# Edge layers of a graph network: the picked one-hots laid and multiplied by column block

## The edit

`pick` is laid block by block (j outside, the five picks inside), and one VectorE instruction writes one block for all five picks, comparing the own slots with the constant j; the array of slot numbers (`slot_id`) and its iota go. TensorE takes the picks block by block and hands VectorE each block back (`s_free`); its products of the gathered rows follow after all 25 blocks. VectorE, between the scans of a chunk, writes the one-hots for the chunk two further on, where it wrote those of the next one.

```diff
--- before.py
+++ after.py
@@ -35,7 +35,8 @@
 FIRST_PICK = [sum(Q - f for f in FETCHES[:q]) for q in range(NQ + 1)]
 PICKED = [q * Q + i for q, f in enumerate(FETCHES) for i in range(f, Q)]
 SCANNED = 2 * CH
-LENT = 13125
+SLICES = 20
+LENT = 11525
 BIG = 3.0e38
 MAGIC = 1.5 * 2.0 ** 23
 PAIR = 4096.0
@@ -170,8 +171,7 @@
             return lent[:, lent_used[0] - columns:lent_used[0]]
 
 
-        pick = lent_columns(PICKS * J * P // 2).bitcast(F16).rearrange("p (a j e) -> p a j e", a=PICKS, j=J)
-        slot_id = lent_columns(J * P // 2).bitcast(F16).rearrange("p (j e) -> p j e", j=J)
+        pick = lent_columns(PICKS * J * P // 2).bitcast(F16).rearrange("p (j a e) -> p j a e", a=PICKS, j=J)
         running = lent_columns(CH * D).rearrange("p (t d) -> p t d", d=D)
         own_slot = lent_columns(PICKS * P).bitcast(F16).rearrange("p (z a e) -> p z a e", z=2, a=PICKS)
         src_row = lent_columns(PICKS * P).bitcast(I32)
@@ -270,7 +270,8 @@
         s_part1 = sem("table_high_halves_ready")
         s_parts = sem("parts_ready")
         s_own = sem("own_slots_ready")
-        s_pick = sem("pick_ready")
+        s_pick = sem("pick_slices_ready")
+        s_free = sem("pick_slices_multiplied")
         s_cross = sem("crossing_ready")
         s_cross_d = sem("crossing_stored")
         s_agg = [sem(f"aggregates_found{g}") for g in range(NG)]
@@ -482,7 +483,6 @@
 
             pool.wait_ge(s_lent, 16)
             pool.wait_ge(s_hmm, 2 * J)
-            pool.iota(slot_id, [[1, J], [0, P]], base=0, channel_multiplier=0, allow_small_or_imprecise_dtypes=True)
             pool.iota(first_node, [[0, 1]], base=0, channel_multiplier=-J, allow_small_or_imprecise_dtypes=True)
             pool.tensor_copy(ident16, ident[:, :])
             pool.memset(all_ones, 1.0).then_inc(s_pickc, 1)
@@ -673,15 +673,16 @@
                                 mm = pe.matmul(bank[q][:, i * D:(i + 1) * D], attr[rows, i * P:(i + 1) * P],
                                                wattr[rows, 1, :], start=(i == 0), stop=False)
                         mm.then_inc(s_amul, 1)
+                        for j in range(J):
+                            pe.wait_ge(s_pick, it * (2 * J) + ((n * NCH + z) * J + j + 1))
+                            for a, t in enumerate(PICKED):
+                                q, i = divmod(t, Q)
+                                for k in range(2):
+                                    mm = pe.matmul(bank[q][:, i * D:(i + 1) * D], pick[:, j, a, :], parts[:, j, k, :],
+                                                   start=False, stop=False)
+                            mm.then_inc(s_free, 1)
                         for q in range(NQ):
                             f = FETCHES[q]
-                            for i in range(f, Q):
-                                a = FIRST_PICK[q] + i - f
-                                pe.wait_ge(s_pick, it * (2 * PICKS) + ((n * NCH + z) * PICKS + a + 1))
-                                for j in range(J):
-                                    for k in range(2):
-                                        pe.matmul(bank[q][:, i * D:(i + 1) * D], pick[:, a, j, :], parts[:, j, k, :],
-                                                  start=False, stop=False)
                             pe.wait_ge(s_gat[z][q], it * (16 * f) + 16 * f * (n * (NCH // 2) + 1))
                             for k in range(2):
                                 mm = pe.matmul(bank[q][:, 0:f * D], ident16,
@@ -794,7 +795,7 @@
                             act.wait_ge(s_gat[z][q], it * (16 * f) + 16 * f * (n * (NCH // 2) + 1))
                         index(z, bass.ds(it * (2 * CH) + (z + 2) * CH, CH))
 
-                        act.wait_ge(s_pick, it * (2 * PICKS) + PICKS * (n * NCH + z + 1))
+                        act.wait_ge(s_pick, it * (2 * J) + J * (n * NCH + z + 1))
                         own(z, it * 32 + 16 * (n * NCH + z + 3))
 
             def index(z, columns):
@@ -962,40 +963,50 @@
                     block_step(b).then_inc(s_dep, 1)
                 dve.wait_ge(s_dep, group_done(k, g))
 
-            def one_hots(z, a, first, last):
-
-                return dve.tensor_tensor(
-                    pick[:, a, first:last, :],
-                    own_slot[:, z, a, :].unsqueeze(1).to_broadcast([P, last - first, P]),
-                    slot_id[:, first:last, :], ALU.is_equal)
+            def one_hots(z, j):
+
+                return dve.tensor_scalar(pick[:, j, :, :].rearrange("p a e -> p (a e)"), own_slot[:, z, :, :].rearrange("p a e -> p (a e)"), float(j), None,
+                                         ALU.is_equal).then_inc(s_pick, 1)
+
+            def scan_step(n, it, z, t):
+                q, i = divmod(t, Q)
+                dve.wait_ge(s_scan, it * (2 * CH) + (SCANNED + n * T + z * CH + t))
+                dve.scalar_tensor_tensor(running[:, t, :], running[:, (t - 1) % CH, :],
+                                         reset[:, bass.ds(it * (2 * CH) + z * CH + t, 1)],
+                                         PS[4 * z + q][:, i * D:(i + 1) * D], ALU.add, ALU.max).then_inc(s_scan, 1)
+
+            def chunk(n, it, z, ahead):
+
+
+                slices = range(J) if ahead else []
+                if ahead:
+                    dve.wait_ge(s_own, it * 2 + (n * NCH + z + 3))
+                for t in range(CH):
+                    if t % Q == 0:
+                        q = t // Q
+                        dve.wait_ge(s_msg, it * (2 * NQ) + (n * NCH * NQ + (z + 2) * NQ + q + 1))
+                        if q % 2 == 0:
+
+                            dve.wait_ge(s_run[q // 2], it * 32 + 16 * (n * NCH + z + 1))
+                    scan_step(n, it, z, t)
+                    for j in slices[t * SLICES // CH:(t + 1) * SLICES // CH]:
+                        dve.wait_ge(s_free, it * (2 * J) + ((n * NCH + z + 1) * J + j + 1))
+                        one_hots(z, j)
+                for j in slices[SLICES:]:
+                    dve.wait_ge(s_free, it * (2 * J) + ((n * NCH + z + 1) * J + j + 1))
+                    one_hots(z, j)
 
             def edges(n, finish):
                 v(dve.memset(running[:, CH - 1, :], -BIG))
-                with dve.Fori(0, NCH // 2) as it:
+                dve.wait_ge(s_own, n * NCH + 2)
+                for j in range(J):
+                    dve.wait_ge(s_free, n * NCH * J + j + 1)
+                    one_hots(1, j)
+                with dve.Fori(0, NCH // 2 - 1) as it:
                     for z in range(2):
-                        for q in range(NQ):
-                            dve.wait_ge(s_msg, it * (2 * NQ) + (n * NCH * NQ + (z + 2) * NQ + q + 1))
-                            if q % 2 == 0:
-
-                                dve.wait_ge(s_run[q // 2], it * 32 + 16 * (n * NCH + z + 1))
-                            bank = PS[4 * z + q]
-                            for i in range(Q):
-                                t = q * Q + i
-
-                                dve.wait_ge(s_scan, it * (2 * CH) + (SCANNED + n * T + z * CH + t))
-                                dve.scalar_tensor_tensor(running[:, t, :], running[:, (t - 1) % CH, :],
-                                                         reset[:, bass.ds(it * (2 * CH) + z * CH + t, 1)],
-                                                         bank[:, i * D:(i + 1) * D],
-                                                         ALU.add, ALU.max
-                                                         ).then_inc(s_scan, 1)
-
-                                if q == 0 and i == 0:
-                                    dve.wait_ge(s_own, it * 2 + (n * NCH + z + 2))
-                                k = Q - FETCHES[q]
-                                a, part = FIRST_PICK[q] + i * k // Q, i % (Q // k)
-                                piece = one_hots(1 - z, a, part * J * k // Q, (part + 1) * J * k // Q)
-                                if part == Q // k - 1:
-                                    piece.then_inc(s_pick, 1)
+                        chunk(n, it, z, True)
+                chunk(n, NCH // 2 - 1, 0, n == 0)
+                chunk(n, NCH // 2 - 1, 1, False)
 
                 dve.wait_ge(s_scan, SCANNED + (n + 1) * T)
                 v(dve.memset(carry_scan[:, 0:1], -BIG))
@@ -1277,8 +1288,8 @@
 
 
             dve.wait_ge(s_own, 1)
-            for a in range(PICKS):
-                one_hots(0, a, 0, J).then_inc(s_pick, 1)
+            for j in range(J):
+                one_hots(0, j)
 
             def layer1_middle(g):
                 leaky(group(H, g), g).then_inc(s_din, 1)
```

## The computation

```python
def _egnn_conv(x, src, dst, edge_attr, W_msg, W_edge, W_root, b):
    msg = x[src] @ W_msg + edge_attr @ W_edge
    agg = jax.ops.segment_max(msg, dst, num_segments=x.shape[0])
    agg = jnp.where(jnp.isneginf(agg), 0.0, agg)
    return agg + x @ W_root + b
c1 = leaky_relu(_egnn_conv(X, src, dst, edge_attr, W1_msg, W1_edge, W1_root, b1))
c2 = leaky_relu(_egnn_conv(c1, src, dst, edge_attr, W2_msg, W2_edge, W2_root, b2))
```

## Where the time went without the edit

| | before |
|---|---|
| device time, median of 3 (lowest to highest) | 1506.28 us (1505.63 to 1511.9) |
| the profiled execution: its time, its span | 1508.66 us, 1506.8 us |
| mean granted clock of TensorE | 0.918 |
| PE busy | 1217.7 us (81%) |
| VectorE busy | 1069.6 us (71%) |
| GpSimd busy | 714.3 us (47%) |
| ScalarE busy | 243.9 us (16%) |
| chain of waits: POOL, PE, issue, DVE, DMA | 33%, 29%, 15%, 11%, 9% of the span |

### One profiled run, no edit

The page is one execution under the profiler, slowest core; times in us unless marked ns, Lnnn a source line. Parts: engine busy times, 40 slices in busy tenths (PEclk is TensorE's granted clock), DMA queues, the critical chain, the costliest instruction groups (busy, mean ns, idle before and its releaser), DMA issues.

```text
span 1506.8 us, 49118 instructions
## 1 busy us (share of the span) xinstructions
PE 1217.7 (81%) x20221; PEld 1146.5 (76%) x20221; DVE 1069.6 (71%) x2491; ACT 243.9 (16%) x545; POOL 714.3 (47%) x674
## 2 busy tenths in 40 slices
PE   1089989868989888998479898999899339879898
PEld 0078889658879788888368888888788339879898
DVE  7699735559888988889328888788888684663322
ACT  0477541320000000000130000000000010000201
POOL 4400000037777777777547777777777540000000
PEclk9999989959999999999659999999999769999999
DMA  5300050014444444434223444444443440000000
GB/s 131 102 2 1 10 213 8 30 51 127 129 119 134 118 136 117 136 113 133 60 70 110 119 134 119 134 119 131 123 133 110 140 147 2 2 1 1 1 8 27
DMA packets 58800, 131.88 MB, mean 88 GB/s; under 512 B 16636, under 2 KB 19181, under 8 KB 57709
## 3 DMA queue, kind: packets, MB, share of 16 engines
q1 hardware_dynamic: 36860, 94.01, 18.3%
q0 software_dynamic: 21872, 36.91, 11.7%
HBM read 78.65 MB, written 52.21 MB: 87 GB/s over the span
## 4 chain that ended last, share of the span: by engine, by line
POOL 33%; PE 29%; issue 15%; DVE 11%; DMA 9%; ACT 1%; POOLq 1%; SPq 0%; DVEq 0%; ACTq 0%
POOL HL L442 31%; PE psall L616 17%; DMA HL<-y_d,idx_ring 7%; PE psall L652 4%; DVE X L1165 3%; DVE X L1164 3%; PE psall L683 2%; POOL A L442 2%; PE psall L633 2%; PE psall L547 1%; PE psall L687 1%; DVE G L920 1%; DMA A<-dst_rows,weights 1%; ACT XT L774 1%; PE psall L558 1%
## 5 line engine op out<-in xcount | busy, mean ns | idle before, releaser
L442 POOL DMA_INDIRECT HL<-y_d,idx_ring x572 | 622.1, 1088 | 226.3 <-issue 224.2
L683 PE MATMUL psall<-G,A 128*128 128x96 f16 x13000 | 617.9, 211 | 0.0
L683 PEld LDWEIGHTS psall<-G,A 128*128 128x128 f16 x13000 | 601.4, 101 | 10.9 <-issue 1.2
L967 DVE TENSOR_TENSOR A<-A 128x768 f16<-128x768 f16 (+3 forms) x837 | 566.9, 678 | 0.0
L986 DVE SCALAR_TENSOR_TENSOR A<-A,reset,psall 128x96 f32<-128x96 f32 x832 | 253.3, 304 | 117.8 <-PE psall L687 110.1
L616 PE MATMUL psall<-HL,A 128*128 128x192 f16 x3125 | 268.3, 250 | 56.1 <-DMA A<-lent_d 40.6
L616 PEld LDWEIGHTS psall<-HL,A 128*128 128x128 f16 x3125 | 266.7, 139 | 57.0 <-DMA A<-lent_d 40.9
L951 DVE TENSOR_REDUCE G<-psall 128x96 f32<-128x192 f32 x125 | 43.4, 356 | 163.8 <-PE psall L616 162.8
L687 PE MATMUL psall<-HL,A 128*128 128x288 f16 (+1 forms) x416 | 82.5, 280 | 85.1 <-DMA HL<-y_d,idx_ring 83.1
L801 ACT ACTIVATE idx_ring<-src_i 128x16 int32 (+1 forms) x54 | 11.5, 215 | 758.3 <-DMA HL<-y_d,idx_ring 758.3
L687 PEld LDWEIGHTS psall<-HL,A 128*128 128x128 f16 x416 | 26.3, 98 | 99.7 <-DMA HL<-y_d,idx_ring 98.0
(11 more groups left out here) (190 smaller groups left out, 695.7 us busy)
## 6 DMA issues: line engine op xcount, KB each, us to landing
run_d<-A SPq DMA_DIRECT2D x104, 384.0 KB
A<-in_src_t SPq DMA_DIRECT2D x54, 320.0 KB
A<-in_edge_attr SPq DMA_DIRECT2D x53, 256.0 KB
HL<-y_d,idx_ring POOLq DMA_INDIRECT x572
lent_d<-A SPq DMA_DIRECT2D x1, 6562.5 KB, 22.3
A<-lent_d SPq DMA_DIRECT2D x5, 1312.5 KB, 5.7
X<-in_x SPq DMA_DIRECT2D x2, 1200.0 KB, 6.1
y_d<-G SPq DMA_DIRECT2D x10, 240.0 KB, 2.0
```

The lines of the kernel that those rows point to most:

```text
L442: return pool.indirect_dma_start(out=dest, out_offset=None, in_=table, in_offset=bass.IndirectOffsetOnAxis(ap=index, axis=0))
L683: pe.matmul(bank[q][:, i * D:(i + 1) * D], pick[:, a, j, :], parts[:, j, k, :], start=False, stop=False)
L967: return dve.tensor_tensor(pick[:, a, first:last, :], own_slot[:, z, a, :].unsqueeze(1).to_broadcast([P, last - first, P]), slot_id[:, fir ...
```

## Timing with the edit

The kernel now needs 1.6% more time.

| | before | after |
|---|---|---|
| device time, median (lowest to highest) | 1509.04 us (1505.63 to 1511.9), 4 runs | 1532.74 us (1530.44 to 1536.42), 4 runs |
| ratio, 95% interval | | 1.016 (1.0125 to 1.0196) |
| span of the profiled execution | 1506.8 us | 1532.0 us |

The account below looks back on a forecast made before the run. The prediction took GpSimd's gathers as the bound, 15.3 us a chunk falling to 14.8: 0.45 us x 50 chunks = 22 us won, 6 us lost at the layers' ends, giving 1490 us, range 1455 to 1535.

Parts of the forecast that it names:

- What bounds the kernel before: Edge layers: GpSimd's gathers, eleven a chunk at 1.088 us and about 0.30 us of issue between two, 15.3 us a chunk.
- The gathers get shorter: GpSimd in the edge layers: shorter VectorE work brings the mean gather near 1.04 us, 14.8 us a chunk.
- VectorE's one-hots: VectorE's fp16 tensor_scalar of 640 columns: about 0.32 us, 0.24 between starts; a chunk costs VectorE 9.7 us, where about 13.
- The new ring: First scan to last, 8.1 us, then store, source rows' load and ScalarE, about 6.4 us: 14.5 us, just under the gathers.
- TensorE asks for the gathered rows only at a chunk's end, so each gather has slack.: Edge layers, TensorE and GpSimd: slack for each gather, leaving only the gathers' own length to win; no separate size given.
- The ends of the layers: Each layer's end: sixteen scans follow the last product instead of four, about 3 us each, 6 us lost.
- The strongest way to slower: VectorE's fp16 tensor_scalar no faster than 0.496 us, 0.41 us apart: ring 17.6 us, 2.3 us more a chunk, about 1620 us.

## Review

### Why the prediction was wrong

Forecast were 1490 us and a faster kernel; measured were 1532.74 us against 1509.04 us, 1.6% slower. That lies inside the range of 1455 to 1535 us and on the wrong side of the kernel before. The main cause is the order of SyncE's queue: the change makes each chunk's first scan and TensorE's first product wait for loads that stand behind a store, which waits for the last scan of the chunk before. With the two loads put ahead of the store and nothing else changed the kernel took 1438.18 us, 94.6 us less; in the kernel before the same edit gained nothing (1523.86 us, 0.9% slower).

- What bounds the kernel before. The prediction said GpSimd's gathers, eleven a chunk at 1.088 us and 0.30 us between them, 15.3 us. This held: the chunk was 15.53 us, and with the loads out of the way the gathers set it again, at 14.18 us.
- The gathers get shorter. It said 1.04 us; they took 0.964 us. Right in kind, and undersized: with the loads ahead of the stores the kernel that has these gathers is 70.4 us faster than the one before (1438.18 against 1508.55 us, measured together). With tensor_tensor put back into it the gathers took 1.237 us and the kernel 1597.4 us. So it is the instruction's form, more than VectorE having less to do. The 0.45 us won a chunk was also a slip: eleven gathers of 1.088 and of 1.04 us are 0.53 us apart.
- VectorE's one-hots. It said 0.32 us for 640 columns, 0.24 us between starts. The row reads 0.340 us, and the way from first to last scan was 8.31 us where 8.1 us were reckoned, in a chunk without waits.
- The new ring. This is the step that failed. It was seen, the way from last scan over store and load to the next first scan, and put at 14.5 us a chunk, "just under the gathers", so it was left out of the sum. Over the 47 turns of both layers in which VectorE works ahead it took 15.93 us from first scan to next first scan, where the gathers themselves came down to 13.9 us. Most of the miss is in its own two terms. With TensorE's clock full during the scans the turn was 15.43 us, 8.44 us of scans where 8.1 were reckoned and 6.99 us back where 6.4 were. The way back was added up from the end of the transfers and ScalarE's 0.83 us, with nothing for the hand-overs between the engines, and its own figures give 6.2 us from the last scan's end (573.52 to 578.9 us, and 0.83 us). In the changed kernel, from ScalarE's end to the first scan alone, it was 0.38 us (577.62 to 578.00 us). With the attributes' load alone moved, TensorE's wait for attributes was gone, the turn was still 15.33 us, as long as before the change, and the kernel took 1517.02 us.
- The second load behind the same store. It was missed, and is the smaller part. The attributes came late to TensorE, 100.8 us over all chunks. In 23 of the 47 turns TensorE ran at a lower clock beside the scans (a mean of 0.57 over 4 us in the one read, after 2.71 us of idleness), and VectorE, which may overwrite a block only behind TensorE, took 9.72 us for its scans and the turn 16.45 us. Moved alone, the attributes' load gave 15.7 us and the source rows' 50.6 us (34 to 70 us by the single executions).
- "TensorE asks for the gathered rows only at a chunk's end, so each gather has slack." True, and of no use here: GpSimd, no longer the bound, waited 75.8 us for TensorE.
- The ends of the layers. It said 3 us lost at each; the last chunk took 1.4 us more in the first layer and 0.3 us less in the second.
- The strongest way to slower. It named the right ring with the wrong reason, a slow tensor_scalar (0.41 us between starts). The instruction was fast; the ring was too long without that.

The sum by measured terms: 25 chunks of +0.57 us are 14.2 us for the first layer, +1.4 us at its end, -3.7 us at its start (a lead from ahead of the edge layers); the second layer, from the transpose of the first to its own, took 472.4 us where it took 459.8 us (739.06 to 1211.46 and 727.08 to 1186.9 us), +12.6 us. Together +24.5 us, of the 25.2 us between the two spans.

### What to carry to other kernels

When an engine is sent further ahead, its inputs are needed earlier: look up for each load what it stands behind in its queue, and whether a store there waits for that same engine. A ring that a sum puts within a few per cent of the bound is no margin, above all if the sum has no term for the hand-overs between engines: here 14.5 us were reckoned and 15.4 us measured at full clock. Lay all loads behind the same store side by side, with what a late engine does to the next one. In this kernel, whose GpSimd issues gathers back to back, the form of VectorE's instructions set their length (0.963 against 1.237 us), so here a long unbroken row of two-source instructions is the first thing to avoid.

### What the hardware showed

How long an indirect gather takes on GpSimd depends on what VectorE runs. Mean of 572 gathers: 1.088 us and 1.107 us in the two kernels with tensor_tensor one-hots of the old order, 0.962 to 0.964 us in the four with tensor_scalar, at chunks from 14.2 to 16.1 us, and 1.237 us with tensor_tensor of 640 columns. The shortest are 0.94 us in all. The rows of the changed kernel (timeline) show gathers beside seven tensor_scalar back to back:

```profile
571.09 0.94 POOL L443 DMA_INDIRECT HL<-y_d,idx_ring  x1 [0.30 <-issue]
571.28 1.89 DVE L968 TENSOR_SCALAR A<-A 128x640 f16<-128x640 f16 x7
...
572.34 0.95 POOL L443 DMA_INDIRECT HL<-y_d,idx_ring  x1 [0.30 <-issue]
```

Two gathers of 0.94 and 0.95 us overlap 1.89 us of unbroken tensor_scalar. In the kernel that has both loads ahead and tensor_tensor one-hots, seven tensor_tensor back to back stretched a gather to 3.37 us, and it ended 0.82 us after them. The Trainium skill, "SBUF — State Buffer", section "Who interferes with whom", says that a VectorE instruction with two SBUF inputs contends with a GpSimd instruction that reads SBUF. The traces agree, by 3.37 us against 0.94 us.

But tensor_scalar can hold a gather up too. One gather does not fit the others, the first of the first layer, beside the 25 one-hots that VectorE writes ahead of it:

```profile
316.56 5.99 DVE L968 TENSOR_SCALAR A<-A 128x640 f16<-128x640 f16 x25
...
319.56 3.84 POOL L443 DMA_INDIRECT HL<-y_d,idx_ring  x1 [38.05 <-issue]
```

It lasts 3.84 us and ends 0.85 us after the last of the 25, much as beside tensor_tensor; in the kernel with tensor_tensor and both loads ahead the same gather lasts 8.01 us and ends 0.87 us after its 25. All four kernels with tensor_scalar have this one gather, at 3.80 to 3.84 us. The same section of the Trainium skill says that a tensor_scalar in a 2-port mode contends with GpSimd and that the second to issue blocks fully. The gather at 319.56 us agrees; the one at 572.34 us, issued 1.06 us into the row of seven and over after 0.95 us, does not, and there the measurement decides. The row of 25 has no wait between its instructions, where in all later rows VectorE waits for a block from TensorE ahead of each. Whether that makes the difference was not tried.

The fp16 tensor_scalar of 640 columns took 0.340 us where that from fp32 took 0.496 us. The Trainium skill, "VectorE: DVE Perf Modes", section "Side-by-side: where the cycles go for N=2048 bf16", has four elements a cycle in the fastest mode, with 8 cycles to fill the pipe and about 150 to begin, at 0.96 GHz; worked out from it, an estimate of 0.331 us. The trace agrees within 3%.
